# The opening of an eight-core attention and feed-forward block: loads cut up, first key pair evacuated in halves, part copies moved to ScalarE and GpSimd, V projected between scores

**Profile.** The page is one execution under the profiler, slowest core; times in us unless marked ns, Lnnn a source line. Parts: engine busy times, 40 slices in busy tenths (PEclk is TensorE's granted clock), DMA queues, the critical chain, the costliest instruction groups (busy, mean ns, idle before and its releaser), DMA issues.

```text
span 84.8 us, 2368 instructions; the slowest of 8 cores (83.5 to 84.8 us)
## 1 busy us (share of the span) xinstructions
PE 76.0 (90%) x668; PEld 40.0 (47%) x668; DVE 60.6 (71%) x139; ACT 52.4 (62%) x108; POOL 13.7 (16%) x44
## 2 busy tenths in 40 slices
PE   2994999999978999999999999999999899989920
PEld 1352642332323434444444544455455675879910
DVE  3109769999969927999999999976563336654670
ACT  2429449122338728969879699697978693223830
POOL 5500007920000100000100100001051000333300
PEclk9999999999999759999999999999999999999996
DMA  0798657783002000300202000000000000000022
GB/s 0 228 176 238 223 90 128 136 158 50 0 8 48 19 0 2 62 8 17 47 0 54 17 2 0 4 14 0 6 0 8 0 0 0 8 0 0 0 62 62
DMA packets 4455, 3.97 MB, mean 47 GB/s; under 512 B 604, under 2 KB 3932, under 8 KB 4444
## 3 DMA queue, kind: packets, MB, share of 16 engines
q1 hardware_dynamic: 4300, 3.57, 19.4%
q10 hardware_dynamic: 144, 0.26, 0.8%
HBM read 1.84 MB, written 0.26 MB: 25 GB/s over the span
## 4 chain that ended last, share of the span: by engine, by line
PE 72%; DMA 8%; DVE 7%; issue 7%; ACT 2%; POOL 0%; SPq 0%; DVEq 0%; ACTq 0%; POOLq 0%
PE ps_o L353 17%; PE ps_a L310 16%; PE ps_b L330 8%; DMA pick<-pick_in 8%; DVE neg_max L741 4%; PE ps_b L259 4%; PE ps_m L386 3%; PE ps_o L377 3%; ACT probs L632 2%; PE ps_a L475 2%; PE ps_a L276 2%; PE ps_b L449 2%; PE ps_m L367 1%; PE ps_b L439 1%; PE ps_o L464 1%
## 5 line engine op out<-in xcount | busy, mean ns | idle before, releaser
L741 DVE TENSOR_REDUCE neg_max<-ps_a 128x1 f32<-128x512 f32 x64 | 40.2, 684 | 4.7 <-PE ps_a L310 4.6
L632 ACT ACTIVATE probs<-ps_b 128x512 f32<-128x512 f32 x62 | 33.8, 596 | 11.0 <-PE ps_b L330 8.9
L310 PE MATMUL ps_a<-k_stack,q_stack 64*128 64x512 bf16 x64 | 21.8, 390 | 1.0
L330 PE MATMUL ps_b<-q_stack,k_stack 64*128 64x256 bf16 x108 | 17.9, 276 | 0.0
L353 PE MATMUL ps_o<-probs,v_ones 128*32 128x256 f32 x224 | 15.9, 402 | 0.0
L310 PEld LDWEIGHTS ps_a<-k_stack,q_stack 64*128 64x128 bf16 x64 | 5.8, 94 | 13.7 <-issue 12.6
L353 PEld LDWEIGHTS ps_o<-probs,v_ones 128*32 128x32 f32 x224 | 6.5, 112 | 5.3 <-issue 3.2
L330 PEld LDWEIGHTS ps_b<-q_stack,k_stack 64*128 64x128 bf16 x108 | 6.3, 95 | 2.8 <-issue 1.2
L943 POOL CAST max_parts<-neg_max 128x8 bf16<-128x8 f32 x7 | 1.3, 191 | 37.5 <-DVE neg_max L741 37.5
L259 PE MATMUL ps_b<-warm 128*128 128x512 bf16 x15 | 5.3, 388 | 0.0
L259 PE MATMUL ps_a<-warm 128*128 128x512 bf16 x8 | 3.4, 609 | 1.6 <-DVE warm L697 1.6
(11 more groups left out here) (135 smaller groups left out, 99.2 us busy)
## 6 DMA issues: line engine op xcount, KB each, us to landing
q_stack<-q_parts SPq DMA_DIRECT2D x14, 64.0 KB, 2.3
k_stack<-k_parts SPq DMA_DIRECT2D x6, 128.0 KB, 3.5
w_int<-ffn_in SPq DMA_DIRECT2D x1, 576.0 KB, 8.2
pick<-pick_in SPq DMA_DIRECT2D x1, 384.0 KB, 6.4
later<-later_in SPq DMA_DIRECT2D x1, 256.5 KB, 6.7
xT<-xT_in ACTq DMA_DIRECT2D x1, 256.0 KB, 3.8
x_rows<-rows_in SPq DMA_DIRECT2D x1, 192.0 KB, 8.2
first<-first_in SPq DMA_DIRECT2D x1, 129.5 KB, 3.7
```

What stands on the lines that cost most here:

```text
L310: pe.matmul(ps_a[:, n % BANKS, :], q_stack[rows, half, g, j // 2, P * t:P * (t + 1)], k_stack[rows, p, :], start=True, stop=True).then_inc ...
L330: last = pe.matmul(b_bank(m)[:, HALF * i:HALF * (i + 1)], k_stack[rows, p, k0:k0 + P], q_stack[rows, half, g, j // 2, :], start=True, stop ...
L632: act.activation(probs[:, u % 2, kp, j, :], b_bank(m), ACT.Exp, scale=SCORE_SCALE).then_inc(exp_done, 1)
L741: dve.tensor_reduce(neg_max[:, u % 2, j % 2, at:at + 1], ps_a[:, n % BANKS, :], AX.X, ALU.max, negate=True).then_inc(a_reduced, 1)
```

**Starting point.**

| | before |
|---|---|
| median of 3 runs | 85.47 us |
| profiled execution | 86.41 us, span of its slowest core 84.8 us |
| spans of the cores | 83.5 to 84.8 us, clock 0.971 to 1.0 |
| busy, TensorE (PE) / VectorE (DVE) | 76.0 us (90%) / 60.6 us (71%) |
| busy, ScalarE (ACT) / GpSimd (POOL) | 52.4 us (62%) / 13.7 us (16%) |
| `first` landed / `xT` landed / `pick` landed, us after issue | 3.7 / 3.8 / 6.4 |

**Reference program.**

```python
# per core: x is [512, 128]; 16 heads of size 8; HIDDEN = 384
qkv = x @ in_w.T + qkv_bias
qp, kp, vp = split(qkv, 3)
scores  = einsum('hsd,htd->hst', heads(qp), heads(kp)) / sqrt(8)   # 16 x 512 x 512
weights = softmax(scores)
attn = concat_heads(einsum('hst,htd->hsd', weights, heads(vp))) @ out_w.T + out_b
x = layernorm(x + attn)
h = silu(x @ (w_gate/127).T) * (x @ (w_up/127).T)
x = layernorm(x + h @ (w_down/127).T)
```

**Modification.**

`first` is loaded in two pieces (K's weights, biases and ones; then Q's weights), `xT` in two halves on two queues, `pick` in two halves, K's on ScalarE's queue. K's pick matmuls wait half by half; the first pair's stack is evacuated in two halves by ScalarE and VectorE at once, and Q's two pairs go to banks of their own and are copied one by one. The repeated parts of K are written by GpSimd and those of Q by ScalarE, where VectorE wrote all of them. The parts of Q's second half are made by ScalarE and GpSimd from a copy `q_late`, where VectorE took the remainder between two maxima. V's four projections move from ahead of the first score to between scores 1 and 4. `LEAD` goes from 12 to 11, `GROWTH` from 5 to 6, the filler before the first `score_b` from 3 matmuls to 1; both rows of the first unit's shift are copied by ScalarE; unit 1's `turn_shift` comes one step later; GpSimd adds the residual biases after the first `split_maxima`.

```diff
-LEAD, GROWTH = 12, 5
+LEAD, GROWTH = 11, 6
-SPREAD_AT, FILL, WARM_STEPS = 9, 3, (1, 4)
+VALUES_AFTER = 1
+SPREAD_AT, FILL, WARM_STEPS = 9, 1, (1, 4)
+FIRST_SHIFT_AT = (3, 1)
-WQ, WK, BIAS_Q, BIAS_K, ONES, FIRST = 0, P, 2 * P, 2 * P + 1, 2 * P + 2, 2 * P + 3
+WK, BIAS_Q, BIAS_K, ONES, WQ, FIRST = 0, P, P + 1, P + 2, P + 3, 2 * P + 3
@@ sync
-            sp.dma_start(first[:, :], first_in).then_inc(first_loaded, 16)
-            sp.dma_start(pick[:, :, :, :, :], pick_in).then_inc(pick_loaded, 16)
+            sp.dma_start(first[:, 0:WQ], first_in[:, 0:WQ]).then_inc(wk_loaded, 16)
+            sp.dma_start(xT[:, HALF:S], xT_in[:, HALF:S]).then_inc(xT_loaded[1], 16)
+            sp.dma_start(first[:, WQ:FIRST], first_in[:, WQ:FIRST]).then_inc(wq_loaded, 16)
+            sp.dma_start(pick[:, 0, :, :, :], pick_in[:, 0, :, :, :]).then_inc(pick_q_loaded, 16)
@@ tensor
-            keep_warm_in(ps_a[:, 0, :], 8)
-            pe.wait_ge(first_loaded, 16)
-            pe.wait_ge(xT_loaded, 16)
+            keep_warm_in(ps_a[:, 0, :], 6)
+            pe.wait_ge(wk_loaded, 16)
             for n in range(2):
+                pe.wait_ge(xT_loaded[n], 16)
                 pe.matmul(ps_b[:, n, 0:HALF], first[:, WK:WK + P], xT[:, cols[n]], start=True, stop=True
                           ).then_inc(k_made, 1)
+            pe.wait_ge(wq_loaded, 16)
...
-            pe.wait_ge(pick_loaded, 16)
+            pe.wait_ge(pick_k_loaded, 16)
             for part, ready in enumerate((k_first, k_second, k_split)):
-                pe.wait_ge(ready, 2)
-                for p in range(2):
-                    last = pe.matmul(ps_a[:, 2 * p, :], pick[:, 1, p, part, :], k_parts[:, K_SLOT[part], :],
+                bounds = dict(start=(part == 0), stop=(part == PARTS - 1))
+                for n in range(2):
+                    pe.wait_ge(ready, n + 1)
+                    last = pe.matmul(ps_a[:, n, 0:HALF], pick[:, 1, 0, part, :], k_parts[:, K_SLOT[part], cols[n]], **bounds)
+                if part == PARTS - 1:
+                    last.then_inc(k_picked, 1)
+                last = pe.matmul(ps_a[:, 2, :], pick[:, 1, 1, part, :], k_parts[:, K_SLOT[part], :], **bounds)
+            last.then_inc(k_picked, 1)
+            pe.wait_ge(pick_q_loaded, 16)
+            for p in range(2):
+                for part, ready in enumerate((q_first, q_second, q_split)):
+                    pe.wait_ge(ready, 1)
+                    last = pe.matmul(ps_b[:, p, 0:HALF], pick[:, 0, p, part, :], q_parts[:, Q_SLOT[part], cols[0]],
                                      start=(part == 0), stop=(part == PARTS - 1))
...
-            last.then_inc(q_picked, 1)
-            pe.wait_ge(later_loaded, 16)
-            for t in range(KT):
-                last = pe.matmul(ps_m[:, t * P:(t + 1) * P], xT[:, t * P:(t + 1) * P], later[:, WV:WV + P],
-                                 start=True, stop=True)
-            last.then_inc(v_made, 1)
+                last.then_inc(q_picked, 1)
+
+            def project_values(t):
+                pe.wait_ge(later_loaded, 16)
+                pe.matmul(ps_m[:, t * P:(t + 1) * P], xT[:, t * P:(t + 1) * P], later[:, WV:WV + P],
+                          start=True, stop=True).then_inc(v_made, 1)
...
             for n in range(LEAD):
                 score_a(n)
-                if n == 0:
-                    pe.wait_ge(q_rested, 1)
-                if n < LEAD - 1:
+                if VALUES_AFTER <= n < VALUES_AFTER + KT:
+                    project_values(n - VALUES_AFTER)
+                elif n < LEAD - 1:
                     keep_warm_in(ps_b[:, BANKS - 1, :], 1 if n else 2)
...
-            pe.wait_ge(q_rested, 2)
+            pe.wait_ge(q_late_kept, 2)
             for m in range(WIDE_FROM):
...
+                    if (m, i) == FIRST_SHIFT_AT:
+                        turn_shift(1, (shift_filled[0], 2))
...
-                if s == SHIFT_AT:
-                    turn_shift(u + 1, (shift_filled[0], 2) if u == 0 else (shift_kept, 1) if u == 1 else (o_rows_made, u - 1))
+                if s == SHIFT_AT and u >= 1:
+                    turn_shift(u + 1, (shift_kept, 1) if u == 1 else (o_rows_made, u - 1))
@@ scalar
-            act.dma_start(xT[:, :], xT_in).then_inc(xT_loaded, 16)
+            act.dma_start(xT[:, 0:HALF], xT_in[:, 0:HALF]).then_inc(xT_loaded[0], 16)
+            act.dma_start(pick[:, 1, :, :, :], pick_in[:, 1, :, :, :]).then_inc(pick_k_loaded, 16)
...
+            second_part(k_rested, 0, k_parts[:, K_SLOT[1], cols[0]], k_rest[:, cols[0]], k_second)
             first_part(q_made, 0, q_parts[:, Q_SLOT[0], cols[0]], ps_b[:, 2, :], bias_q, q_first)
-            for n in range(2):
-                second_part(k_rested, n, k_parts[:, K_SLOT[1], cols[n]], k_rest[:, cols[n]], k_second)
+            second_part(k_rested, 1, k_parts[:, K_SLOT[1], cols[1]], k_rest[:, cols[1]], k_second)
             second_part(q_rested, 0, q_parts[:, Q_SLOT[1], cols[0]], q_rest[:, cols[0]], q_second)
-            first_part(q_made, 1, q_parts[:, Q_SLOT[0], cols[1]], ps_o, bias_q, q_first)
             act.wait_ge(k_picked, 1)
-            act.activation(k_stack[:, 0, :], ps_a[:, 0, :], ACT.Identity, bias=first[:, ONES:ONES + 1]
+            act.activation(k_stack[:, 0, cols[0]], ps_a[:, 0, 0:HALF], ACT.Identity, bias=first[:, ONES:ONES + 1]
                            ).then_inc(k_stacked[0], 1)
-            act.wait_ge(q_picked, 1)
-            act.copy(q_stack[:, 0, 0, :, :].rearrange("p j s -> p (j s)"), ps_a[:, 1, :]).then_inc(q_stacked, 1)
-            act.wait_ge(v_made, 1)
+            for p in range(2):
+                act.wait_ge(q_picked, p + 1)
+                act.copy(q_stack[:, 0, 0, p, :], ps_b[:, p, 0:HALF]).then_inc(q_stacked[p], 1)
+            act.copy(q_parts[:, 3:5, cols[0]], q_parts[:, 2:3, cols[0]].to_broadcast([P, 2, HALF])).then_inc(q_repeated, 1)
+            act.wait_ge(q_second, 1)
+            act.copy(q_parts[:, 6, cols[0]], q_parts[:, 5, cols[0]]).then_inc(q_repeated, 1)
+            act.wait_ge(q_made, 2)
+            act.activation(q_late[:, :], ps_o[:, 0:HALF], ACT.Identity, bias=bias_q).then_inc(q_late_kept, 1)
+            act.activation(q_parts[:, Q_SLOT[0], cols[1]], ps_o[:, 0:HALF], ACT.Identity, bias=bias_q).then_inc(q_late_kept, 1)
+            act.wait_ge(v_made, KT)
             act.copy(v_rows[:, :, :].rearrange("p t n -> p (t n)"), ps_m[:, :]).then_inc(v_kept, 1)
-            second_part(q_rested, 1, q_parts[:, Q_SLOT[1], cols[1]], q_rest[:, cols[1]], q_second)
+            second_part(q_late_rested, 0, q_parts[:, Q_SLOT[1], cols[1]], q_rest[:, cols[1]], q_second)
...
-            keep_shift_rows(0, 0)
+            for hh in range(2):
+                keep_shift_rows(0, hh)
@@ vector
             for n in range(2):
                 rest(k_first, n, k_rest, ps_b[:, n, :], bias_k, k_parts, k_rested)
+            third_part(k_rested, k_second, 0, k_rest, k_parts[:, K_SLOT[1], :], k_parts[:, K_SLOT[2], :], k_split)
             rest(q_first, 0, q_rest, ps_b[:, 2, :], bias_q, q_parts, q_rested)
-            for n in range(2):
-                third_part(k_rested, k_second, n, k_rest, k_parts[:, K_SLOT[1], :], k_parts[:, K_SLOT[2], :], k_split)
+            third_part(k_rested, k_second, 1, k_rest, k_parts[:, K_SLOT[1], :], k_parts[:, K_SLOT[2], :], k_split)
             third_part(q_rested, q_second, 0, q_rest, q_parts[:, Q_SLOT[1], :], q_parts[:, Q_SLOT[2], :], q_split)
-            repeat(k_parts, slice(5, 8, 2), 2, slice(0, S), k_repeated)
-            repeat(k_parts, slice(6, 7), 3, slice(0, S), k_repeated)
             dve.wait_ge(k_picked, 1)
+            dve.tensor_scalar(k_stack[:, 0, cols[1]], ps_a[:, 1, 0:HALF], first[:, ONES:ONES + 1], None, ALU.add
+                              ).then_inc(k_stacked[0], 1)
+            dve.wait_ge(k_picked, 2)
             dve.tensor_scalar(k_stack[:, 1, :], ps_a[:, 2, :], first[:, ONES:ONES + 1], None, ALU.add
-                              ).then_inc(k_stacked[1], 1)
-            repeat(q_parts, slice(3, 5), 2, cols[0], q_repeated)
-            repeat(q_parts, slice(6, 7), 5, cols[0], q_repeated)
+                              ).then_inc(k_stacked[1], 2)
...
             for n in range(LEAD):
                 maxima(n)
-                if n == 0:
-                    rest(q_first, 1, q_rest, ps_o, bias_q, q_parts, q_rested)
-                if n == SPREAD_AT + 0:
-                    keep_shift_rows(0, 1)
@@ gpsimd
-            pool.wait_ge(q_rested, 2)
+            pool.wait_ge(k_first, 2)
+            pool.tensor_copy(k_parts[:, 5:8:2, :], k_parts[:, 2:3, :].to_broadcast([P, 2, S])).then_inc(k_repeated, 1)
+            pool.wait_ge(k_second, 2)
+            pool.tensor_copy(k_parts[:, 6, :], k_parts[:, 3, :]).then_inc(k_repeated, 1)
+            pool.wait_ge(q_late_kept, 2)
+            pool.tensor_tensor(q_rest[:, HALF:2 * HALF], q_late[:, :], q_parts[:, Q_SLOT[0], HALF:2 * HALF], ALU.subtract
```

(82 more changed lines are left out.)

**After the run.** New time over old: 1.0749, so slower.

The changed kernel took 91.91 us in the median of 4 runs (91.66 to 92.27), against 85.61 us (85.3 to 86.05) for the kernel before in the same session. The ratio is 1.0749, with a 95% interval of 1.0698 to 1.0799. It is 6.3 us slower, where 83.3 us was forecast.

A forecast was written before the change was run, and what follows sets the result against it. The opening's chain of waits, then TensorE and VectorE's maxima, were taken to bound the kernel. Gains of 1.8, 0.3 and up to 0.7 less about 0.6 gave 85.5 - 2.2 = 83.3 us, 8 in 10 between 82.6 and 84.5.

The forecast's parts named there:

- a term of 0.6 us: Opening up to the steady part: about 0.6 us taken off the gain for GpSimd and for tiles waiting on maxima.
- the step that failed: First split of maxima: GpSimd, busy with part copies, may do it up to 0.5 us after they are ready.
- V's move: Stretch ahead of the first score: V's projections leave it, taking 0.89 us out.
- The rival that the forecast did name: GpSimd's slow copies hold back fills and first split; with more uneven TensorE work 86.0 us; slower overall given 0.04.
- The first maximum: End of the opening: first maximum at about 9.8 us against 11.59, a gain of 1.8 us.
- the loads: Start of the opening: smaller loads land in time for K to be projected about 0.8 us sooner.
- the parts of K: Opening, after the projections: parts of K and Q ready some 0.6 us earlier.
- the forecast had them 0.3 us shorter: First maxima: VectorE loses its second remainder and the gap around it; second maximum 0.69 us after the first, not 0.99.
- 2.2 was forecast: Whole kernel: steady part begins 2.0 to 2.4 us sooner and most reaches the end, 85.5 - 2.2 us.
- 0.7 for the shift copy: Before the first exponential: VectorE loses the 0.69 us shift copy, ScalarE's two cost less; up to 0.7 us gained.

**Why the prediction was wrong.**

The main cause of the 6.3 us: the changed kernel leaves TensorE idle for 1.3 us, from 17.6 us on the earliest core and 19.2 us on the latest, behind a late instruction of GpSimd, and the clock granted to TensorE falls, in the profiled execution, from 1.0 to 0.5 on all eight cores within 2.4 us after that and stays there for 13.7 to 17.1 us. Idle time of 1.4 us at the same place, put into the kernel before by clearing a scratch tile, gave 92.25 us against 86.27; a core that had the idle time and kept its clock ended at 84.1 us, where the cores with the long fall ended at 88.9 to 90.3. Splitting the first maxima before V's biases in the changed kernel gave 86.12 us, and filling the idle time with zeros, the delay left as it was, gave 87.55. Timed from a core's own first maximum to its end, the delay alone costs 1.2 us in the kernel before (73.0 against 71.8 to 71.9) and the fall of 17.1 us another 5.1 to 5.3 (78.1 to 78.3); in the changed kernel it is 70.9 us with the split in time, about 1.3 more with the delay alone, and 77.6 to 77.7 with the fall of 17.1 us.

The granted clock takes two values in these traces, 0.5 and 1.0, and it began low and rose after the first matmuls. At 0.5 matmuls of zeros, 512 columns each, start 427 ns apart, which is 1.2 columns per ns, and at 1.0 they start 216 ns apart, which is 2.4. The page "TensorE: Matmul & The Clock Gate" of the Trainium skill, section "What's actually happening", puts it so: "the default state is throttled, and activity releases the throttle", at 1.2 and 2.4 GHz, and the traces agree with both levels.

How GpSimd came to be late. The forecast allowed that GpSimd may split the first maxima up to 0.5 us after they are ready, and priced that as plain delay, within a term of 0.6 us. This is the step that failed. The split came 1.2 us late, and what it cost was 1.3 us of delay and over 5 us of slow clock. The lateness came from a second step: V's move was priced as pure gain, because TensorE did it off the path, and the engines that use V were not followed. V's projections stand between scores 1 to 4, so ScalarE's copy of V waits for the fourth (14.5 to 16.1 us, in the kernel before 11.3 to 12.0); ScalarE makes the second part of Q's late half only after that copy; GpSimd waits for this part and stands in order ahead of V's biases (1.69 us), and the split stands behind these. With V's projections put back ahead of the scores and all else changed, GpSimd was idle when the maxima came, and the kernel took 85.84 us.

The rival that the forecast did name, GpSimd's copies holding back the first split, with 86.0 us, had the right place and the wrong size: without a word on the clock it could not reach 91.9. What held the split back was not the copies either, but the wait for V. The signs were in the profile of before: one core with a fall of the clock for 3.4 us ended 1.1 us after the median of its die (the four cores of its half of the chip), although TensorE was no less busy there (3.58 of 4.00 us from 24 to 28 us) than on cores 2 and 3 (3.56 and 3.58), whose clock held.

The first maximum was put at 9.8 us against 11.59, a gain of 1.8 and the largest term of the forecast. It came at 11.5 us in the median of the cores, against 11.75, and even this 0.25 does not hold: over the 32 cores of the four profiled executions with the new opening and 6 matmuls of zeros at its start the median is 11.7, and over the 16 cores of the two with the old opening it is 11.7 too. On the slowest core of the changed kernel it came 1.1 us later (12.65).

What became of the terms, in the median of the eight cores unless said otherwise. First, the loads: K's second half was projected from 5.04 us on against 5.83, 0.8 us sooner as forecast, though only 0.3 sooner over all the executions just named (5.56 against 5.82). Second, the parts of K were no sooner: the third parts ended at 9.42 us against 9.02. In both kernels ScalarE makes the second part of K's second half only after the first part of Q, and VectorE the third part only after Q's remainder; Q's weights, now a load of their own, kept TensorE waiting for 0.25 to 1.15 us on five of the eight cores, as here on core 0:

```profile
6.76 0.67 PE L277 MATMUL ps_b<-xT,first 128*128 128x256 f32 x2 [1.15 <-DMA first<-first_in]
```

VectorE's subtraction for those third parts, 0.42 us long before, also took up to 0.96 us while GpSimd copied. Third, V: from the last pick matmul to the first score it was 0.8 to 0.9 us with V's projections between and 0.2 to 0.3 without, so the move was worth 0.6 us there and not 0.9; but the projections then stood between the scores, and the first eight maxima took 5.78 us and not 5.40, where the forecast had them 0.3 us shorter. Fourth, the clock: on cores 3 and 4 the full clock was granted only at 11.0 and 10.4 us, before at 4.5 and 4.7. In five profiled executions with 6 matmuls of zeros at the start 10 of 40 cores rose at 9.8 us or later; in three with 8 (one of them with the new opening) none of 24 rose later than 7.5.

Where the remaining gain went. With the split in time, cores whose clock held end at 82.7 us in the median against 83.6: 0.9 us better, where 2.2 was forecast. All of it lies behind the first maximum: from the split to the first exponential 1.0 us is gained (2.62 us and not 3.63, where the forecast had 0.7 for the shift copy), the first eight maxima take 0.4 us more, and some 0.3 us is gained later. The kernel took 86.12 us against 86.27 all the same, since the mean clock was below 0.985 on 31 of 80 core spans (19 of 152 before) and the time is that of the slowest of eight cores. More zeros cut these to 3 of 80 and cost 0.7 to 0.8 us, so that it took 86.03 us. What decides on which core the clock falls, and why the fall after the idle time lasts up to 17.1 us and others 3.4, is not settled by these runs.

**What to carry to other kernels.**

Before work is moved to another engine or to a later slot of TensorE, follow it through the queues of all who use it: here a projection taken out of TensorE's way came back as a late split, two queues further on. Price idle time of TensorE in an opening that is only just kept busy with zeros not at its length but at what the clock may cost: here 1.3 us of it cost 4.4 us more than the same delay with TensorE kept busy (91.91 against 87.55 us). And read spans and clocks of all cores, since a gain that most cores have is lost if one in eight falls.

**What the runs showed of the hardware.**

A core's clock fell around idle time of 1.26 to 1.40 us, with TensorE otherwise busy, on 8 of 8 and 7 of 8 cores of two profiled executions, from 0.4 us before the end of the idle time to 2.4 us after it; once low, it stayed so for up to 17.1 us though TensorE was busy for 9.00 of 9.00 us. With the idle time filled, none of eight cores fell before 28.2 us. From its first maximum to its end a core lost 0.9 to 1.7 us by a fall of 3.4 us, and 5.1 to 5.3 us by one of 17.1 us.

VectorE and GpSimd were not independent. A subtraction of 128x256 by VectorE, with two inputs in SBUF, took 0.42 us alone and up to 0.96 us when it began inside a bf16 copy of GpSimd. The changed kernel, core 0:

```profile
6.33 1.04 POOL L923 COPY k_parts<-k_parts 128x1024 bf16<-128x1024 bf16 x1 [3.14 <-ACT k_parts L608]
6.69 0.95 DVE L739 TENSOR_TENSOR k_parts<-k_rest,k_parts 128x256 bf16<-128x256 f32 x1
9.24 0.41 DVE L739 TENSOR_TENSOR q_parts<-q_rest,q_parts 128x256 bf16<-128x256 f32 x1
```

The first of them began inside the copy (6.33 to 7.37 us) and ended 0.27 us after it. So did, within 0.01 us, all sixteen subtractions for K's third parts on the eight cores, whether they began early in a copy or late; they took 0.43 to 0.96 us. "SBUF — State Buffer" of the Trainium skill, section "SBUF: two separate sides", says that the port pair the two share is "an exclusive lock, not a bandwidth split" and names VectorE's operations with two SBUF inputs; the trace agrees. VectorE's operation with one input in PSUM did not grow: the remainder of K took 0.48 us in both kernels, also where it overlapped the copy (core 0, 6.28 to 6.76 us).
